# POOL issues the last stores and two weight loads, and the last tiles' places are computed earlier in the passage between two stages

**Trace summary.** The page is one execution under the profiler, slowest core; times in us unless marked ns, Lnnn a source line. Parts: engine busy times, 40 slices in busy tenths (PEclk is TensorE's granted clock), DMA queues, the critical chain, the costliest instruction groups (busy, mean ns, idle before and its releaser), DMA issues.

```text
span 772.4 us, 19550 instructions
## 1 busy us (share of the span) xinstructions
PE 725.3 (94%) x4299; PEld 614.6 (80%) x4300; DVE 481.7 (62%) x1863; ACT 347.3 (45%) x965; POOL 457.1 (59%) x398
## 2 busy tenths in 40 slices
PE   7899999999999999999969998999999999999990
PEld 6688797888879788887538887888888888888880
DVE  4376676767667576657629755666666666666650
ACT  3232233323323233222129755666666666666560
POOL 6441864766557575554706638687746686864584
PEclk9899999999999999999989999999999999999995
DMA  6684431514323133138725749899868998996696
GB/s 204 228 291 158 122 115 49 156 40 144 114 76 125 34 116 114 38 123 273 272 73 61 100 52 136 111 139 138 107 80 101 124 125 111 134 112 84 79 139 86
DMA packets 67604, 94.35 MB, mean 122 GB/s; under 512 B 30432, under 2 KB 33120, under 8 KB 65376
## 3 DMA queue, kind: packets, MB, share of 16 engines
q0 software_dynamic: 26224, 40.65, 38.9%
q1 hardware_dynamic: 41328, 53.08, 22.6%
HBM read 39.63 MB, written 54.07 MB: 121 GB/s over the span
## 4 chain that ended last, share of the span: by engine, by line
PE 70%; DMA 14%; DVE 5%; issue 4%; ACT 3%; POOLq 2%; SPq 1%; POOL 0%; DVEq 0%; ACTq 0%
PE bank L638 67%; DMA out<-y_sb,tok_i 12%; PE bank L691 1%; PE bank L855 1%; POOLq L456 1%; DMA xt<-in_x 1%; DMA wrow<-in_cond_w,cond_row 1%; DVE z_lo L893 1%; DVE wd_lo L893 1%; DVE x L1051 1%; DMA row_t<-q_rows 0%; DVE z L1062 0%; ACT m_all L484 0%; DVE sg L1057 0%; ACT x1T L504 0%
## 5 line engine op out<-in xcount | busy, mean ns | idle before, releaser
L465 POOL DMA_INDIRECT out<-y_sb,tok_i x143 | 234.0, 1636 | 147.8 <-issue 62.0
L404 POOL DMA_INDIRECT q_rows<-rows,slot_i x128 | 126.5, 988 | 127.4 <-issue 108.3
L638 PEld LDWEIGHTS bank<-qxT,m_tile 128*128 128x128 f32 x1144 | 148.7, 192 | 23.2 <-issue 12.9
L638 PE MATMUL bank<-qxT,m_tile 128*128 128x128 f32 x1144 | 152.6, 276 | 5.4 <-ACT qxT L606 2.8
L630 ACT ACTIVATE y_sb<-bank,row_t 128x512 f32<-128x512 f32 x143 | 98.4, 688 | 94.5 <-PE bank L638 83.9
L638 PE MATMUL bank<-wd_hi,z_hi 128*128 x286 | 124.6, 436 | 0.0
L638 PE MATMUL bank<-wd_lo,z_hi 128*128 x286 | 112.9, 395 | 0.0
L638 PE MATMUL bank<-wd_hi,z_lo 128*128 x286 | 111.6, 390 | 0.0
L1203 DVE TENSOR_TENSOR z<-sg,bank 128x256 f32<-128x256 f32 x143 | 60.1, 420 | 50.5 <-ACT sg L594 50.1
L893 DVE TENSOR_TENSOR z_lo<-z,z_hi 128x256 fp32r<-128x256 f32 x175 | 75.2, 430 | 8.4 <-ACT z_hi L516 8.4
L594 ACT ACTIVATE sg<-bank 128x256 f32<-128x256 f32 x143 | 55.0, 385 | 31.8 <-PE bank L638 27.9
(11 more groups left out here) (159 smaller groups left out, 1377.6 us busy)
## 6 DMA issues: line engine op xcount, KB each, us to landing
stage<-in_gate_up SPq DMA_DIRECT2D x17, 1024.0 KB, 7.5
xt<-in_x SPq DMA_DIRECT2D x32, 256.0 KB, 2.9
out<-x SPq DMA_DIRECT2D x32, 256.0 KB, 3.3
wd_raw<-in_down SPq DMA_DIRECT2D x16, 512.0 KB, 6.1
q_rows<-pad_big SPq DMA_DIRECT2D x16, 330.0 KB, 5.0
row_t<-q_rows SPq DMA_DIRECT2D x143, 10.0 KB, 3.9
out<-y_sb,tok_i POOLq DMA_INDIRECT x143, 5.6
q_rows<-rows,slot_i POOLq DMA_INDIRECT x128, 2.9
```

Of the source, the lines that this page charges most:

```text
L404: pool.indirect_dma_start(out=q_rows, out_offset=bass.IndirectOffsetOnAxis(ap=slot_i[:, t % U, k:k + 1], axis=0), in_=rows[:, t % U, k, :] ...
L465: pool.indirect_dma_start(out=out, out_offset=bass.IndirectOffsetOnAxis(ap=tok_i[:, p:p + 1], axis=0), in_=y_sb[:, p, :], in_offset=None, ...
L638: return pe.matmul(o, lhsT, rhs, start=start, stop=stop)
```

**Timings so far.**

| what | value |
| --- | --- |
| time, median of 3 runs | 770.68 us (770.33 to 771.88) |
| the profiled execution | 774.25 us, its span 772.4 us |
| PE busy | 725.3 us (94%) |
| DVE, ACT, POOL busy | 481.7, 347.3, 457.1 us |
| scatters (`q_rows<-rows,slot_i`), POOL | 128, 988 ns each, 2.9 us from issue to landing |
| adds (`out<-y_sb,tok_i`), POOL | 143, 1636 ns each, 5.6 us from issue to landing |
| load of a tile's rows (`row_t<-q_rows`), SP | 143, 3.9 us from issue to landing |
| PE busy from 480 to 550 us | 69.84 of 70 us |
| PE busy from 389 to 410 us | 13.52 of 21 us |

**Task.**

```python
# layer 0: the sequence axis of each batch entry is mixed by one of 16 matrices of 32x32
y = einsum('bct,bcd->bdt', x, cond_weights[itok_B_0_15])
probs = softmax(y @ W_gate.T); top_p, top_i = top_k(probs, 2)          # 8 LoRA experts of rank 16
route_w = sum(one_hot(top_i, 8) * (top_p / sum(top_p))[..., None], -2)
x = x + y @ W_base.T + b_base + einsum('bner,eor->bno', (y . A) * route_w, B)

# layer 1: one of 8 adapters of rank 16 for each batch entry, then a mixture of 16 experts (top 4) and a shared one
q = x @ B_sel.T;  h = q @ A_sel.T
scores = sigmoid(h @ gate_w.T) + bias
topk_w, topk_idx = top_k(scores, 4); topk_w = topk_w / (sum(topk_w) + 1e-20)
cw = sum(one_hot(topk_idx, 16) * topk_w[..., None], axis=1)
z = silu(h @ Wg[e].T) * (h @ Wu[e].T);  out = sum_e (z * cw[:, e]) @ Wd[e].T
out = out + silu(h @ Sg.T) * (h @ Su.T) @ Sd.T
x = x + out
```

**Patch.** On DVE, the places (`slot_i`) of tile NT-5 and the top 4 of tile NT-4 are computed inside the last step of the first stage, ahead of `sum_out`, and in the passage each `ranked` is followed at once by the `routing` that makes that tile's places; `shared_z`, `shared_low`, `mask_q` and `sum_out` move behind some of them. PE's and ACT's orders are changed to match. The stores of the last two tiles and the loads of the down weights of experts 14 and 15 are issued by POOL, after its last scatter, and no more by SP ahead of the row loads. ACT's wait for stores, scatters and ranks moves from ahead of the second stage into its tile 1, and with it the splits of the down weights move by one tile: tiles 1 to 12 in place of 0 to 11.

```diff
--- before.py
+++ after.py
@@ -191,7 +191,7 @@
             "exp0", "r0_step", "hw_ready", "hwT_mm", "hwT_lo", "base_mm", "r_mm", "x1_ready", "x1T_mm", "x1T_ready",
             "q_mm", "qT_ready", "s_mm", "exp1", "r1_step", "w_ready", "mask_ready", "rank_mm", "rank_step",
             "rank_done", "row_step", "rows_ready", "m_mm", "m_ready", "t_step", "tab_ready", "tab_mm", "tables",
-            "sgu_mm", "tanh", "szz", "sz", "sz_hi", "sz_lo", "sy_mm", "o1_ready",
+            "last_out", "sgu_mm", "tanh", "szz", "sz", "sz_hi", "sz_lo", "sy_mm", "o1_ready",
             "wd_hi", "wd_lo", "qx_ready", "qx_mm", "qxT_ready", "gu_mm", "silu", "z_ready", "z_hi", "z_lo", "m_tile",
             "y_mm", "y_ready", "tok_ready", "dve_held", "pool_held")}
 
@@ -225,6 +225,10 @@
         def adds(u):
 
             return 16 * u + 16
+
+        def outs(p):
+
+            return 16 * len(range(p, NT - 2, U))
 
         def passes(eng, n, count, lag, lead, body):
             first_u = -(-(lag + n) // n)
@@ -326,12 +330,6 @@
             load_stage(sent + 1)
             store(NT - 3)
             load_stage(sent + 2)
-            store(NT - 2)
-            store(NT - 1)
-
-            sp.wait_ge(s["m_mm"], NE - 1)
-            for e in FREE_FOLD:
-                load_down(e)
 
             sp.wait_ge(s["tables"], 1)
             sp.wait_ge(s["spare_out"], 16 * SPARE)
@@ -348,7 +346,8 @@
 
             passes(sp, V, NS, 0, 0, tile_step)
             for p in range(U):
-                sp.wait_ge(x1_out[p], 16 * (NT // U))
+                sp.wait_ge(x1_out[p], outs(p))
+            sp.wait_ge(s["last_out"], 16 * 2)
             for p in range(V):
                 sp.wait_ge(added[p], adds(-(-(NS - p) // V)))
 
@@ -444,9 +443,19 @@
                 if tile(t):
                     scatter(t)
 
+
+
+            for t in range(NT - 2, NT):
+                pool.wait_ge(s["o1_ready"], t + 1)
+                pool.dma_start(out[t * P:(t + 1) * P, :], x1[:, t % U, :]).then_inc(s["last_out"], 16)
+            pool.wait_ge(s["m_mm"], NE - 1)
+            for e in FREE_FOLD:
+                pool.dma_start(wd_raw[:, IC * e:IC * e + IC, :], down[:, IC * e:IC * e + IC, :]).then_inc(wd_in[e], 16)
+
             pool.wait_ge(s["tables"], 1)
             for p in range(U):
-                pool.wait_ge(x1_out[p], 16 * (NT // U))
+                pool.wait_ge(x1_out[p], outs(p))
+            pool.wait_ge(s["last_out"], 16 * 2)
             for p in range(V):
                 pool.wait_ge(added[p], 16)
 
@@ -561,13 +570,13 @@
 
             turned_hw(NT - 1)
             shared_tanh(NT - 3)
+            exp_and_rows(NT - 3)
             turned_x1(NT - 2)
-            exp_and_rows(NT - 3)
             turned_x1(NT - 1)
+            exp_and_rows(NT - 2)
             folded(LAST_FOLDS[0])
-            exp_and_rows(NT - 2)
+            exp_and_rows(NT - 1)
             shared_high(NT - 3)
-            exp_and_rows(NT - 1)
             folded(LAST_FOLDS[1])
             shared_tanh(NT - 2)
             folded(LAST_FOLDS[2])
@@ -577,15 +586,6 @@
             shared_high(NT - 1)
             folded(LAST_FOLDS[4])
             act.preload_act_table(ACT.Silu)
-
-
-            act.wait_ge(s["rank_done"], NT)
-            act.wait_ge(s["sy_mm"], NT)
-            for p in range(V):
-                act.wait_ge(added[p], 16)
-            for p in range(U):
-                act.wait_ge(x1_out[p], 16 * (NT // U))
-                act.wait_ge(scat[p], 16 * K1 * (NT // U))
 
             def silu(t, i, p):
                 act.wait_ge(s["gu_mm"], t + 1)
@@ -620,8 +620,18 @@
                     turned(V * v + w, index(v, w), w)
                 if isinstance(u, int) and V * u + p == 0:
                     folded(LAST_FOLDS[5])
-                if isinstance(u, int) and EARLY <= V * u + p + EARLY < E1:
-                    high(V * u + p + EARLY)
+                if isinstance(u, int) and V * u + p == 1:
+
+                    act.wait_ge(s["rank_done"], NT)
+                    act.wait_ge(s["sy_mm"], NT)
+                    for n in range(V):
+                        act.wait_ge(added[n], 16)
+                    act.wait_ge(s["last_out"], 16 * 2)
+                    for n in range(U):
+                        act.wait_ge(x1_out[n], outs(n))
+                        act.wait_ge(scat[n], 16 * K1 * (NT // U))
+                if isinstance(u, int) and 1 <= V * u + p <= LATE:
+                    high(V * u + p + EARLY - 1)
                 v, w = back(u, p, 2, V)
                 if live(v, w, V, NS):
                     act.wait_ge(s["y_mm"], V * v + w + 1)
@@ -796,23 +806,23 @@
 
             f = LAST_FOLDS
             turn_hw(NT - 1)
+            rank(NT - 4)
+            fold(f[0], [0])
             shared_gate_up(NT - 3)
+            scores(NT - 3)
+            turn_x1(NT - 2)
             lora(NT - 1)
-            turn_x1(NT - 2)
-            scores(NT - 3)
-            fold(f[0], [0])
+            fold(f[0], [1])
             adapter_in(NT - 2)
-            rank(NT - 4)
-            fold(f[0], [1])
             turn_x1(NT - 1)
+            rank(NT - 3)
             scores(NT - 2)
             fold(f[0], [2, 3])
-            rank(NT - 3)
             adapter_in(NT - 1)
             fold(f[1], [0])
+            rank(NT - 2)
             scores(NT - 1)
             fold(f[1], [1, 2])
-            rank(NT - 2)
             shared_down(NT - 3)
             fold(f[1], [3])
             rank(NT - 1)
@@ -1115,6 +1125,10 @@
                     shared_low(step - 3)
                 if step >= 4:
                     ranked(step - 4)
+                if step == NT - 1:
+
+                    routing(NT, NT, NT - 5)
+                    routing(NT, NT - 4, NT)
                 if tile(step + 1):
                     low_y(step + 1)
                 if step == 0:
@@ -1136,21 +1150,21 @@
 
             sum_x1(NT - 2)
             low_hw(NT - 1)
-            routing(NT, NT - 4, NT - 5)
+            ranked(NT - 4)
+            routing(NT, NT, NT - 4)
+            routing(NT, NT - 3, NT)
             sum_x1(NT - 1)
-            ranked(NT - 4)
             mask_q(NT - 2)
-            routing(NT, NT - 3, NT - 4)
+            ranked(NT - 3)
+            routing(NT, NT - 2, NT - 3)
+            mask_q(NT - 1)
             shared_z(NT - 3)
-            ranked(NT - 3)
-            mask_q(NT - 1)
-            routing(NT, NT - 2, NT - 3)
-            shared_low(NT - 3)
             ranked(NT - 2)
             routing(NT, NT - 1, NT - 2)
-            sum_out(NT - 3)
+            shared_low(NT - 3)
             ranked(NT - 1)
             routing(NT, NT, NT - 1)
+            sum_out(NT - 3)
 
 
             dve.wait_ge(s["rank_done"], NT)
@@ -1248,8 +1262,8 @@
                 if live(v, w, V, NS):
                     spread(v, w)
                     fetch_weights(v, w, e)
-                if isinstance(u, int) and EARLY <= V * u + p + EARLY < E1:
-                    split_low(V * u + p + EARLY)
+                if isinstance(u, int) and 1 <= V * u + p <= LATE:
+                    split_low(V * u + p + EARLY - 1)
 
             passes(dve, V, NS, 3, 2, tile_step)
 
```

**Effect.** The kernel now needs 0.8% less time.

The changed kernel takes 764.57 us (median of four runs, 764.06 to 764.96) against 770.50 us of the kernel before beside it, a ratio of 0.992 with a 95% interval of 0.9903 to 0.9937, or 5.9 us (4.9 to 7.5). The profiled execution of the changed kernel took 764.89 us, its span 763.1 us. The one profiled before took 774.25 us, 3.75 us above those 770.50, so the difference of the two spans (9.3 us) overstates the gain.

What follows compares the result with a forecast made beforehand. The prediction took PE to set the time nearly everywhere, with its hole from 389 to 410 us where the change acts; 5.6 + 2.0 - 0.7 = 6.9 us saved gave 763.8 us, range 760.5 to 768.2.

Steps and rivals of the forecast that it cites:

- the row load: Start of second stage: first row load freed from SP's last store and weight loads; tile 0's spread 5.5 to 5.8 us earlier.
- the clock: PE after the gap before the second stage: with a gap near 1 us, not 6, the clock mostly holds, saving 2 us.
- PE's stalls: In the passage: DVE does routing ahead of the sum and mask releasing PE's shared products; PE may stall, costing 0.7 us.
- The scatters: On POOL: early places move all scatters up by at most 3.96 us; last lands near 383, row load issues near 384.
- The slower outcome: Tail tiles: early routing delays PE's last shared product some 4 us, using up the row load's gain; about 773 us, chance 0.05.
- the shift then carries to the end: After 410 us: PE is full again, so a shift of its start carries to the end; no separate size.

**Why the prediction was right although three of its terms were off.**

The main cause of the outcome is that the first row load of the second stage no longer stands behind SP's last store and two weight loads. With this move, and ACT's wait and splits one tile later, and nothing else of the change, the kernel took 0.988 of the time before (0.9861 to 0.99), more than the whole change gained beside it on the same chip (0.9916). With the earlier places alone it was slower, 1.0047. When the stores and weight loads were moved to POOL on top of those places, and nothing else, the ratio went from 1.0047 to 0.9953, so this move alone is worth 7.2 us. The parts add up: 3.6 us lost by the new orders, 7.2 us gained by the move, and 2.5 us gained by the later wait and splits (0.9953 to 0.992) make 6.1 us, against 5.9 us measured.

The forecast was 763.8 us by a sum of 6.9 us: 5.6 for the row load, 2.0 for the clock, less 0.7 for PE's stalls. Measured were 764.57 us and 5.9 us. To size the terms, both traces are read from the same point, the first load of down weights, which SP issues when PE's last base product is done: 353.12 us before and 352.00 us after. The 1.12 us between them lie ahead of the passage and are counted apart: over the nine traces this point lies anywhere from 352.00 to 354.06 us, in no order of the kernels.

| step | before us | after us | difference |
| --- | --- | --- | --- |
| from that point to the start of DVE's last sum | 34.60 | 37.31 | +2.71 |
| from there to the first spread | 6.58 | 0.93 | -5.65 |
| first transposition to the products of tile 1 | 7.44 | 4.66 | -2.78 |
| from there to the down products of tile 0 | 4.18 | 3.03 | -1.15 |
| sum | | | -6.87 |

PE's lines for the last two steps, first before, then after:

```profile
394.80 0.45 PE L855 MATMUL bank<-ident,qx 128*128 128x128 f32 x1 [6.26 <-DVE qx L1217]
395.04 3.64 PE L638 MATMUL bank<-stage,aa_sb 128*128 128x512 f32 x4
402.24 1.05 PE L638 MATMUL bank<-qxT,m_tile 128*128 128x128 f32 x8
406.42 0.49 PE L638 MATMUL bank<-wd_hi,z_hi 128*128 x1
```

```profile
390.74 0.30 PE L865 MATMUL bank<-ident,qx 128*128 128x128 f32 x1 [0.61 <-DVE qx L1231]
390.89 1.96 PE L648 MATMUL bank<-stage,aa_sb 128*128 128x512 f32 x4
395.40 1.05 PE L648 MATMUL bank<-qxT,m_tile 128*128 128x128 f32 x8
398.43 0.48 PE L648 MATMUL bank<-wd_hi,z_hi 128*128 x1
```

- **The row load: right, 5.65 us against 5.6.** Before, SP waited for the last sum (done at 388.42 us), issued the store and two loads, and reached the row load at 390.98; it took 3.30 us while the 512 KB loads kept the DMA engines busy, 0.95 of 390 to 392 us (1.55 us with those loads issued later). After, it went out at 386.48, ahead of the last sum. By the Trainium skill, page "DMA: Bandwidth & Descriptors", section "Anatomy of one DMA — SWDGE (gpsimd) path", DMA engines do not wait on semaphores; a wait is served on the issuing sequencer before dispatch. The trace agrees: the store's wait on SP held back a load that had nothing to do with it, though the last scatter, issued at 383.77 us, had landed after 2.1 us.
- **The scatters: issued earlier as forecast, landed no earlier.** I said that the places computed in the last step move all scatters up by at most 3.96 us, that the last one lands near 383 us and that the row load goes out near 384. The issue did move: from the common point the last scatter is issued after 27.00 us in place of 30.65. But the row load went out at 386.48, 2.5 us later than forecast, after SP had waited 5.5 us for the scatters to land. I had taken 2.9 us for a scatter to land; the last one took 2.1 us before, and 6.2 us in the second profiled execution of the changed kernel. From the common point it landed after 32.8 us before and after 33.3 us in that execution. In it the last scatter was issued 0.75 us behind SP's load of 1 MB of folded weights, which took 5.9 us, and before 7.1 us behind it; that this load held the scatter up is argued and not shown by a run. The error had no price, because the last sum was done later than the rows in any case: with the stores on POOL and the old orders the last scatter landed at 386.51 us, and the first spread came only 0.3 to 0.4 us after the last sum. Even a landing as early as forecast could have saved no more than that.
- **PE's stalls: the term that was mis-sized, 2.71 us and not 0.7.** I named the mechanism, that DVE does routing ahead of the sum and mask for which PE waits, but did not follow it through the passage. PE waited 0.93 us for the last tile's transposition, because DVE had not yet written the mask of the tile before, and 1.56 us (0.29 before) for a low half; some 0.5 us more are not assigned. The new orders alone gave the same: 37.35 us from the common point to the last sum, against 34.59 us with the old orders and the stores on POOL. PE's shared products are in one order with the folds, so each wait delays the last sum. Two kernels that differ in these orders alone show it in the time, side by side on one chip: 767.05 us with the new ones, 764.57 us with the old. The slower outcome that I had described, shared products that come some 4 us late, was thus under way at two thirds of its size, and the row load's gain outweighed it.
- **The clock: right in kind, 2.78 us in this trace and not 2.0.** Before, PE was idle for 6.26 us, the granted clock was 0.50 from 394 to 400 us, and the half fold took 3.64 us; after, the gap is 0.61 us and the half fold takes 1.96. Filling the gap of the kernel before with 24 matmuls whose result is not used brought the same 2.8 us in the trace and 1.8 us of time. The price is not the same in every execution: with the new orders alone and a gap of 6.04 us the half fold took 3.25 us and the whole step 6.05 us, 1.4 us above the 4.66, so the 2.0 us lie between the two traces. The Trainium skill, page "TensorE: Matmul & The Clock Gate", section "What's actually happening", has two levels of the clock, 1.2 GHz (4/8) and 2.4 GHz (8/8), and ties the lower one to an idle PE. The trace agrees: 1.00 from 384 to 392 us, and 0.50 from 394 to 400 us behind the idle stretch.
- **The later splits: missing from the sum, 1.15 us.** Before, ACT's first split stood at tile 0 ahead of the copy that tile 2 needs, and PE waited 1.41 us for it; one tile later it waits 0.87 us, and two shorter waits behind it shrink as well. With the splits put back into the whole change this step is 4.18 us again. With the wait and the splits put back into the whole change the ratio was 0.9953, 2.5 us slower than the 0.992 of the whole change: ACT then also waits for POOL's last store, which landed at 394.51 us in that run, with PE's first rows already there, and PE waited 1.45 us for it. The 1.15 and the 1.45 us together are about the 2.5.

So two errors nearly cancelled: 2.0 us too little for PE's stalls, 1.9 us too little for the clock and the splits. That the terms add up to 6.87 us where 6.9 were forecast is luck; the row load's term is not. That the shift then carries to the end was right: POOL's first add came 7.65 us earlier, its last add 8.5 us, of which 1.12 us were there before the passage and some belong to the slow profiled execution of before. The difference between 6.87 us of the table and 5.9 us timed lies within the interval.

**What to carry to other kernels.**

An engine that issues DMAs in program order makes every later one wait for the earlier one's semaphore, so put stores that wait for the last result behind the loads that start the next stage, or on an engine that is idle there (POOL was, for 26 us); here that was worth 7.2 us. Before moving work forward on the engine that fills a queue, look at who waits for what it does in the meantime: the scatters were issued 3.65 us sooner and landed no sooner, and the products that PE shared with DVE ended 2.7 us later. Count a transfer from its issue to its landing beside whatever else moves at that time: the same scatter took 2.1 us in one place and 6.2 us in another. A gap in PE's work costs more than its length: here 6.3 us of idle time cost 2.8 us more in slow matmuls behind it, and 1.4 us in another trace.

**What the runs showed of the hardware.**

- The same row load of 10 KB took 3.08 to 3.30 us to land right behind two 512 KB loads, and 1.55 to 1.67 us ahead of them. A later one in the changed kernel, issued at 394.20 us while those loads were under way, took 2.9 us.
- An indirect scatter of 128 rows took 2.1 us from issue to landing on quiet DMA engines (0.08 busy from 384 to 386 us before), and 6.2 us in the changed kernel when it was issued 0.75 us behind a load of 1 MB.
- POOL's direct DMAs cost it little: 0.58 to 0.80 us for a store of 256 KB and 1.08 to 1.13 us for two loads of 512 KB each.
- The clock can fall in the middle of real work. With 24 matmuls in the gap PE was busy for 0.59 us of 400 to 402 and 1.73 of 402 to 404, at 1.00 and 0.75, and then had 0.50 from 404 to 406. In the whole change PE had idled for 0.87 us only at that place, and the clock stayed at 1.00. It also stayed there in the whole change with the splits put back, with PE busy for 0.67 us of 400 to 402 and 1.73 of 402 to 404, so this idle time alone does not tell when it falls.
- A float32 matmul of 128x128 that repeats into the same bank took 0.229 us (42 in 9.62 us), shown in the trace as two records.
